# State-space scan on Trainium2: the product with C moved from VectorE to TensorE transposes and scaled ScalarE evictions

**Profile.** One profiled execution on the slowest core, in us unless ns is written; L12 is line 12 of the kernel. 1 busy time (PEld: TensorE's weight loads), 2 busy tenths in 40 slices (PEclk: granted clock), 3 DMA queues, 4 the chain that ended last, 5 costly groups with the idle time before them and its releaser, 6 DMA issues. The chain is left out here.

```text
span 962.7 us, 14423 instructions; the slowest of 8 cores (946.5 to 962.7 us)
## 1 busy us (share of the span) xinstructions
PE 726.9 (76%) x5076; PEld 408.4 (42%) x5076; DVE 608.0 (63%) x1206; ACT 418.6 (43%) x829; POOL 409.5 (43%) x344
## 2 busy tenths in 40 slices
PE   3477777867869998868978798867556566877876
PEld 1011344644423333235756476643223233665465
DVE  4499443543698784068755675457799976646533
ACT  4532122421306656635763476336533423644552
POOL 3276202201202222239931786131796827913821
PEclk9589987977999999989999999889577997999888
DMA  5883000003720000021110011001555510100110
GB/s 149 241 179 88 11 1 22 11 1 90 180 77 26 2 2 2 1 64 23 36 23 7 9 35 33 12 17 47 162 177 163 153 52 15 36 20 12 23 23 12
DMA packets 18502, 53.85 MB, mean 56 GB/s; under 512 B 3983, under 2 KB 6415, under 8 KB 17263
## 3 DMA queue, kind: packets, MB, share of 16 engines
q1 hardware_dynamic: 18431, 52.93, 21.1%
HBM read 44.00 MB, written 1.64 MB: 47 GB/s over the span
## 5 line engine op out<-in xcount | busy, mean ns | idle before, releaser
L1684 DVE TENSOR_REDUCE causal_peak_parts<-psum 128x1 f32<-128x512 f32 (+3 forms) x152 | 91.6, 653 | 16.2 <-PE psum L1512 8.8
L2454 POOL TENSOR_TENSOR arena<-arena,w_minus_half 128x16 f32<-128x16 f32 x27 | 78.6, 2910 | 36.2 <-DVE arena L2307 36.2
L1635 ACT ACTIVATE arena<-psum 128x512 f32<-128x512 f32 (+1 forms) x152 | 74.4, 598 | 42.8 <-PE psum L1543 38.2
L1002 POOL TENSOR_TENSOR arena<-arena 128x1024 f32<-128x1024 f32 (+1 forms) x33 | 74.9, 2284 | 23.7 <-POOLq L701 11.8
L1455 POOL TENSOR_SCALAR_AFFINE_SELECT arena<-arena 128x128 f32<-128x128 f32 (+2 forms) x88 | 30.0, 344 | 126.5 <-ACT arena L1635 123.2
L2197 ACT ACTIVATE arena<-psum,arena 128x128 f32<-128x128 f32 x208 | 56.6, 383 | 56.4 <-DVE arena L2323 56.4
L1943 PE MATMUL psum<-weights_layers,arena 128*128 128x512 f32 x108 | 61.6, 699 | 16.8 <-DVE arena L2296 9.5
L997 ACT ACTIVATE psum<-arena,weights_later 128x1024 f32<-128x1024 f32 x32 | 35.7, 1118 | 58.7 <-DVE arena L1038 58.7
L1509 PE MATMUL psum<-arena 128*128 128x512 bf16 (+3 forms) x192 | 54.8, 329 | 8.3 <-DVE causal_peak_parts L1684 6.3
L1543 PE MATMUL psum<-arena 128*128 128x512 bf16 (+3 forms) x192 | 51.1, 332 | 8.3 <-ACT arena L1635 5.8
L2449 POOL TENSOR_TENSOR arena<-arena 128x1024 f32<-128x1024 f32 x23 | 54.2, 2355 | 6.3 <-DVE arena L2296 6.3
(11 more groups left out here) (363 smaller groups left out, 1727.1 us busy)
## 6 DMA issues: line engine op xcount, KB each, us to landing
arena<-scan_rows_large SPq DMA_DIRECT2D x32, 512.0 KB, 4.5
arena<-scan_rows_small SPq DMA_DIRECT2D x32, 256.0 KB, 5.5
arena<-arena SPq DMA_DIRECT2D x54, 130.0 KB, 2.4
arena<-in_c_pads SPq DMA_DIRECT2D x4, 896.0 KB
arena<-causal_parts SPq DMA_DIRECT2D x18, 192.0 KB
weights_layers<-in_pack_layers SPq DMA_DIRECT2D x1, 3378.0 KB, 21.6
weights_later<-in_pack_later SPq DMA_DIRECT2D x1, 2094.5 KB, 12.0
causal_parts<-arena SPq DMA_DIRECT2D x6, 192.0 KB, 6.1
```

The source lines that it names most:

```text
L1002: pool.tensor_tensor(inputs[i % 4][:, span], lane(k, i % LANES)[:, span], DU[:, i // J, span], ALU.mult).then_inc(input_up.sem, 1)
L1635: act.activation(probs_of(r, kt)[:, heads[0]:heads[0] + len(heads), lo:hi], place, ACT.Exp, scale=SCALE).then_inc(probs.sem, 1)
L1684: dve.tensor_reduce(part[:, heads[0]:heads[0] + len(heads), qt, half:half + 1].rearrange("p h a -> p (h a)"), place[:, 0:len(heads) * size ...
L2454: pool.tensor_tensor(RN[:, s4, :], SS[:, s4, :], k.minus_half[:, 0:2 * HEADS], ALU.pow).then_inc(rn_in.sem, 1)
```

**Timings so far.**

| what | value |
|---|---|
| median of 3 runs | 963.27 us (952.53 to 967.49) |
| the profiled execution: span of its slowest core (6), which is its own time | 962.7 us |
| spans of the eight cores | 946.5 to 962.7 us |
| busy: PE, DVE, ACT, POOL | 76%, 63%, 43%, 43% of the span |
| first scan starts, last scan starts | 682.8 us, 777.9 us |

**Task.**

```python
D_INNER, D_STATE, DT_RANK = 256, 16, 64
h = layernorm(x, ln_g, ln_b)
x_h, res = split(h @ W_in.T, [D_INNER])
x_h = silu(causal_depthwise_conv(x_h, conv_w) + conv_b)
dt, Bm, Cm = split(x_h @ W_x.T, [DT_RANK, DT_RANK + D_STATE])
dt = softplus(dt @ W_dt.T + b_dt)
A = -exp(A_log)
# scan over positions t, state ht: D_INNER x D_STATE
ht = exp(dt_t[..., None] * A) * ht + dt_t[..., None] * Bm_t[:, None, :] * x_t[..., None]
y_t = sum(ht * Cm_t[:, None, :], axis=-1)
y = (y + x_h * D_param) * silu(res)
out = residual + alpha * (y @ W_out.T)
```

**Change tried.** C of the last 512 positions is no longer spread over the partitions. Each step's state, positions 512 to 1,023, is turned by four TensorE transposes so that positions lie on partitions; ScalarE evicts each 128x128 piece with a scale per partition, which is C of that state; four products with the identity as moving operand turn it back and add it up in PSUM. The 132 positions ahead of them stay with VectorE, with C in SBUF, spread by a DMA. The bfloat16 splitting of C, its selection matrix and its DMA go. Preparation and scan share one block, with waits between engines in place of the meeting. The operations that prepare the second run (two additions, two products, one copy) move from GpSimd to VectorE.

Preparation and the block:

```diff
-    prepare(...); scan_large(...)            # each with nc.Block()
+    first = prepare(...)
+    then = scan_large(k, first, ...)
+    with nc.Block() as block:
+        @block.sync
+        def _(sp):
+            first.sync(sp)
+            then.sync(sp)
...
-            remainder(0); second_part(0); third_part(0); remainder(1)
             positive(1)
...
-            pool.tensor_copy(PARTS[0:NPART, of(0)], XT[0:NPART, of(0)]).then_inc(first.sem, 1)
-            pool.tensor_copy(PARTS[0:NPART, of(1)], XT[0:NPART, of(1)]).then_inc(first.sem, 1)
+        sp.dma_start(kept_edge, XT[0:NS, NEEDED:NEEDED + EDGE]).then_inc(stored.sem, 16)
...
+        sp.dma_start(C_EDGE, kept_edge.rearrange("n t -> (n t)").partition_broadcast(P).rearrange("p (n t) -> p n t", n=NS)).then_inc(edge_in.sem, 16)
...
+        for b in range(PER_HALF):
+            of_b = slice(BANK + b * P, BANK + (b + 1) * P)
+            for hf in range(HV):
+                mm = pe.matmul(bank[0][:, NS * b:NS * (b + 1)], U[:, hf, of_b], XW[:, hf, 0:NS], start=hf == 0, stop=hf == HV - 1)
+        mm.then_inc(cols_up.sem, 1)
...
+        dve.tensor_copy(C_COLS, bank[0][:, 0:PER_HALF * NS]).then_inc(cols_in.sem, 1)
```

The scan, TensorE:

```diff
-            def spread_c(i):
-                for c, span in spans:
-                    mm = pe.matmul(bank[2 + c][:, span], sel(i % J), parts(c)[:, span], start=True, stop=True)
+        def turn(i):
+            pe.wait_ge(scanned.sem, scanned.at(i + 1))
+            if i >= 2:
+                pe.wait_ge(scaled.sem, scaled.at(i - 1))
+            for b in range(NB):
+                mm = pe.transpose(time_rows(i, b), state[:, i % 2, BANK + b * P:BANK + (b + 1) * P], k.ident)
+            mm.then_inc(turned.sem, 1)
+        def fold(i):
+            last = i % J == J - 1
+            pe.wait_ge(edged.sem, edged.at(i + 1))
+            pe.matmul(bank[6][:, PRE:], k.ident, W_EDGE[:, i % 2, :], start=False, stop=last, skip_group_check=True)
+            pe.wait_ge(scaled.sem, scaled.at(i + 1))
+            for b in range(NB):
+                mm = pe.matmul(bank[7][:, b * P:(b + 1) * P], weight[:, i % 2, b * P:(b + 1) * P], k.ident, start=False, stop=last, skip_group_check=True)
+            mm.then_inc(folded.sem, 1)
+        own_term(0)
+        turn(0)
+        for i in range(N):
+            if i + 1 < N:
+                turn(i + 1)
+            if i == J:
+                own_term(1)
+            fold(i)
```

ScalarE and VectorE:

```diff
+        def scale(i):
+            act.wait_ge(turned.sem, turned.at(i + 1))
+            if i >= 2:
+                act.wait_ge(folded.sem, folded.at(i - 1))
+            for b in range(NB):
+                c = J * b + i % J
+                hs = act.activation(weight[:, i % 2, b * P:(b + 1) * P], time_rows(i, b), ACT.Copy, scale=C_COLS[:, c:c + 1])
+            hs.then_inc(scaled.sem, 1)
+        decays(0)
+        decays(1)
+        for i in range(N):
+            if i + 2 < N:
+                decays(i + 2)
+            scale(i)
...
-                dve.tensor_tensor(weight[:, i % 2, PRE:], state[:, i % 2, PRE:], two(2)[:, PRE:], ALU.mult).then_inc(weighted.sem, 1)
+            dve.tensor_tensor(W_EDGE[:, i % 2, :], state[:, i % 2, PRE:BANK], C_EDGE[:, i % J, :], ALU.mult).then_inc(edged.sem, 1)
+        def second_run(i):
+            if i == 3:
+                dve.tensor_tensor(RAW[:, 1, :], DELTA[:, 1, 0:BANK], LOG[:, 0:BANK], ALU.add).then_inc(late.sem, 1)
+            elif i == 4:
+                dve.tensor_tensor(DELTA[:, 1, BANK:], DELTA[:, 1, BANK:], LOG[:, BANK:SEQ], ALU.add).then_inc(late.sem, 1)
+            elif i == 6:
+                dve.tensor_tensor(DU[:, 1, 0:BANK], RAW[:, 1, :], U[:, 1, 0:BANK], ALU.mult).then_inc(late.sem, 1)
+            elif i == 8:
+                dve.tensor_tensor(DU[:, 1, BANK:], DELTA[:, 1, BANK:], U[:, 1, BANK:], ALU.mult).then_inc(late.sem, 1)
+            elif i == 10:
+                dve.tensor_copy(DELTA[:, 1, PRE:BANK], RAW[:, 1, PRE:BANK])
+                dve.memset(DELTA[:, 1, PRE - 1:PRE], 0.0)
+            elif i == 11:
+                suffix_sums(dve, RAW[:, 1, :], DELTA[:, 1, :], PRE).then_inc(reached.sem, 1)
```

More of the change, by code:

```diff
@@ L655, in mamba_large, with _ @@
     LOG = k.arena[3][:, 2 * SEQ:3 * SEQ + 2]
-    REST, XT = k.arena6[:, 0:SEQ], k.arena6[:, 2 * SEQ:3 * SEQ]
-    PARTS = k.arena[5].bitcast(BF16)[:, 0:SEQ]
+    XT = k.arena6[:, 2 * SEQ:3 * SEQ]
+    EDGE = BANK - NEEDED
+    mem = ExitStack()
+    C_EDGE = mem.enter_context(nc.sbuf_tensor("m7_edge", [P, NS, EDGE], F32))[:, :, :]
+    C_COLS = k.arena[5][:, 0:PER_HALF * NS]
+    W_EDGE = k.arena[5][:, 128:128 + 2 * EDGE].rearrange("p (s t) -> p s t", s=2)
     kept = nc.dram_tensor("scan_rows_large", (NS, SEQ), F32).ap()
+    kept_edge = nc.dram_tensor("scan_rows_edge", (NS, EDGE), F32).ap()
     def rows(j):
         return [(slice(0, P), kept[j:j + 1].rearrange("a t -> (a t)").partition_broadcast(P))]
[L663 to L666, removed]
+    first = prepare(k, FT, LEFT, TAPS, XW, SW, U, R, DELTA, DU, TMP, RAW, LOG, XT, C_EDGE, C_COLS, HV, ROW, NS, EDGE, kept, kept_edge, rows)
+    then = scan_large(k, first, DELTA, DU, RAW, LOG, U, R, C_EDGE, C_COLS, W_EDGE, rows, [k.arena[5][:, n * SEQ:(n + 1) * SEQ] for n in (2, 3)])
+    with nc.Block() as block:
[3 more added lines that the diff above has]
+            then.sync(sp)
+        @block.tensor
+        def _(pe):
+            first.tensor(pe)
+            then.tensor(pe)
+        @block.scalar
+        def _(act):
+            first.scalar(act)
+            then.scalar(act)
+        @block.vector
+        def _(dve):
+            first.vector(dve)
+            then.vector(dve)
+        @block.gpsimd
+        def _(pool):
+            first.gpsimd(pool)
+            then.gpsimd(pool)
     project_back(k, [R[:, hf, :] for hf in range(HV)], [w["w7_outT"][:, hf, :] for hf in range(HV)], w["alpha"], first=NEEDED // P)
@@ L674, in suffix_sums, with prepare @@
     return dve.tensor_tensor_scan(into[:, count - 2::-1], back, back, 0.0, ALU.add, ALU.max)
[L677 removed]
+def prepare(k, FT, LEFT, TAPS, XW, SW, U, R, DELTA, DU, TMP, RAW, LOG, XT, C_EDGE, C_COLS, HV, ROW, NS, EDGE, kept, kept_edge, rows):
     nc, w, bank, psum = k.nc, k.w, k.bank, k.psum
@@ L920, in prepare, with sync @@
-    for count in (edge, left_edge, normed, weights, negated, taps_up, folded, x_first, x_second, copied):
-        count.passed(1)
-    for count in (x_up, first, rest, mid, done, summed, size, shifted_size):
-        count.passed(2)
-    for count in (turned, left_up, delta_up):
-        count.passed(3)
-    for count in (u_up, right_up, right, d_up, decay, log, d_taken):
-        count.passed(4)
-    left.passed(6)
-    conv.passed(3 * (KC - 1))
-def scan_large(k, DELTA, DU, RAW, LOG, U, R, parts, rows, sel, spare):
-    nc, w, bank = k.nc, k.w, k.bank
-    J, RUNS, LANES = 16, 2, 4
+    def sync(sp):
+        sp.wait_ge(x_first.sem, x_first.at(1))
+        sp.dma_start(kept_edge, XT[0:NS, NEEDED:NEEDED + EDGE]).then_inc(stored.sem, 16)
+        sp.dma_start(kept[:, of(0)], XT[ROW:ROW + NS, of(0)]).then_inc(stored.sem, 16)
+        sp.wait_ge(stored.sem, stored.at(32))
+        sp.dma_start(C_EDGE, kept_edge.rearrange("n t -> (n t)").partition_broadcast(P).rearrange("p (n t) -> p n t", n=NS)).then_inc(edge_in.sem, 16)
+        sp.wait_ge(x_second.sem, x_second.at(1))
+        sp.dma_start(kept[:, of(1)], XT[ROW:ROW + NS, of(1)]).then_inc(stored.sem, 16)
+        sp.wait_ge(stored.sem, stored.at(16 * (HALVES + 1)))
+        for j in range(2):
+            load_lanes(k, sp, j, j, rows)
@@ new lines, in tensor, with turn, project_left, project_right @@
+    def tensor(pe):
+        def turn(c):
+            for j in range(PER_HALF):
+                mm = pe.transpose(place_of("turn", c, 0)[:, P * j:P * (j + 1)], k.ZZ[:, c * PER_HALF + j, :], k.ident)
+            mm.then_inc(turned.sem, 1)
+        def project_left(c, hf):
+            pe.matmul(place_of("left", c, hf), w["w7_inT"][:, hf * P:(hf + 1) * P], FT[:, of(c)], start=True, stop=True).then_inc(left_up.sem, 1)
+        def project_right(c, hf):
+            q, span = HV + hf, gated(c)
+            pe.matmul(place_of("right", c, hf)[:, span], w["w7_inT"][:, q * P:(q + 1) * P], FT[:, of(c)][:, span],
+                      start=True, stop=True).then_inc(right_up.sem, 1)
+        def of_channels(c, hf):
+            mm = pe.matmul(place_of("x", c, 0), XW[:, hf, :], U[:, hf, of(c)], start=hf == 0, stop=hf == HV - 1)
+            if hf == HV - 1:
+                mm.then_inc(x_up.sem, 1)
+        def steps(c, hf):
+            pe.matmul(place_of("d", c, hf), SW[:, hf * P:(hf + 1) * P], XT[:, of(c)], start=True, stop=True).then_inc(d_up.sem, 1)
+        turn(0)
+        turn(1)
+        pe.wait_ge(normed.sem, normed.at(1))
+        project_left(0, 0)
+        project_left(0, 1)
+        project_right(0, 0)
+        project_right(0, 1)
+        pe.wait_ge(turned.sem, turned.at(3))
+        project_left(1, 1)
+        pe.wait_ge(taps_up.sem, taps_up.at(1))
```

(277 more changed lines are left out.)

315 lines of the change are left out of this document (11 added, 304 removed).

**Outcome.** Run time went up by 3.4%.

The changed kernel took 995.0 us (median of 4 runs, 985.09 to 1,024.77) against 964.07 us for the kernel before (median of 4); the ratio of the runs kept is 1.0337, 95% interval 1.0269 to 1.0406. The change is slower; the prediction was 951 us.

A forecast was written before the change was run, and what follows sets the result against it. GpSimd, at 2.35 us per step, was to replace VectorE as the scan's bound. Shorter steps 6.5 to 8 us, moved operations minus 1, GpSimd's lead 2, preparation 3 to 4, given as 12 to 13 together: 951 us, range 937 to 964.

The forecast's parts named there:

- The step that failed: In the scan, VectorE's product with C over the 132 positions left to it was estimated at 0.25 us.
- a suffix sum: Ahead of the second run, VectorE's suffix sum was to stay at 7.10 us.
- VectorE's step without the wait: In the scan, VectorE's time per state step was to fall from 2.66 to about 2.15 us.
- Steps: In the scan, state steps were to come every 2.4 to 2.5 us, with GpSimd the longest at 2.35 us.
- ScalarE's four scaled evictions: In each scan step, four 128x128 evictions were to add 1.1 us, making ScalarE's step 2.2 us.
- TensorE's step: In the scan, TensorE was to need about 1.8 us per step, 3.4 us at half clock.
- The way to a slower kernel: TensorE staying at half clock, plus the three-engine chain: about 22 us more, some 983 us; slower by over 2%: 0.07.
- Preparation: Before the scan, dropping the splitting of C and using one block were to save 3 to 4 us.
- GpSimd's first product: In preparation, one block was to let GpSimd begin 2 us earlier.
- shorter steps: In the scan, 32 steps at 0.2 to 0.25 us less each were to save 6.5 to 8 us.
- the second run's operations: Four additions and products moving from GpSimd to VectorE, 2.5 us, half hidden, were to cost 1 us.
- GpSimd's lead in the suffix sum: During the 7.10 us suffix sum, GpSimd might run three steps ahead, saving 2 us.

**Why the prediction was wrong.**

The prediction was 951 us, 937 to 964; the kernel took 995.0 us.

**The main cause.** In these traces a VectorE instruction that reads two tensors from SBUF does not run beside a GpSimd elementwise instruction that has started: it waits at least for that instruction's end. The change cut VectorE's product with C from 644 positions to 132 and at the same time moved C for them from PSUM to SBUF. The shorter product took 2,216 ns at the median in place of 820; 286 ns is what it takes with that one factor read from PSUM. The 32 of them were busy for 56.8 us, of which 32 x 0.286 = 9.2 us is work and 47.6 us, by this difference, is waiting. With the factor read from PSUM and all else of the change as it was, the kernel took 948.8 us instead of 995.0, 46 us less, and this stage, from the first transpose of preparation to the last product with the gate, 111.5 to 115.1 us instead of 158.3 to 161.0. With the factor alone moved to SBUF in the kernel before, that kernel went from 968.0 to 995.0 us, and its stage from 130.4 to 133.1 us to 158.2 to 160.0.

**Why each step pays.** GpSimd multiplies the inputs of the scan into four buffers. Once all are full it may start a product only when a scan ends and frees one; VectorE's edge product comes 0.23 us later, behind the short decay product. So each step meets a fresh GpSimd instruction and sits out nearly all of it: 2.36 + 1.76 = 4.12 us a step. With GpSimd's instruction cut to half the positions, 1.27 us, the step was 3.04 us.

The Trainium skill, GPSIMD Engine Reference, section "8. Key points", says that GpSimd shares its SBUF interfaces with VectorE and contends with VectorE instructions in a 2-port performance mode or with two SBUF inputs. The traces agree: two SBUF inputs 2,216 ns, one SBUF and one PSUM input 286 ns, and the scan, whose decay lies in PSUM, 1,544 to 1,557 ns with GpSimd busy or idle.

**The step that failed** is the cost of VectorE's product over the positions that stay with it: "What is left, 132 positions, I estimate at 0.25 us". The size was near enough for the work (286 ns); what it left out is the wait, 2.2 us in place of 0.29 at the median. It took a duration from the shape alone and not from where the operands lie. The same prediction held a term that could have shown this: a suffix sum that VectorE does once ahead of the second run, taken at 7.10 us, which "stays". It too reads SBUF twice, and of the two suffix sums in the profile before, the one with GpSimd idle took 0.94 us:

```profile
L674 DVE TENSOR_TENSOR_SCAN arena<-arena x2: 941/4020/7099, 678.4 to 716.7; 128x379 f32<-128x379 f32 x2
```

```profile
713.75 9.25 POOL L1002 TENSOR_TENSOR arena<-arena 128x1024 f32<-128x1024 f32 x4
```

The slow one began at 716.71 us and ended at 723.81, just behind GpSimd's run of four, which ended at 723.00. It was a wait for GpSimd like that of the changed kernel, once in place of 32 times, and was read as a fixed cost. (This one was passed by two more GpSimd instructions; why is open.) After the change it took 0.91 us: it began at 726.41 us with GpSimd idle, and the GpSimd instruction that began at 726.62 us took 2.85 us in place of 2.36. There GpSimd waited.

**The rest of the sum.**
- VectorE's step without the wait was put at 2.15 us: with the factor in PSUM it measured 2.13 us. Steps were put at 2.4 to 2.5 us with GpSimd the longest: they took 2.35 us on the mean, GpSimd's own time.
- ScalarE's four scaled evictions were put at 1.1 us: they took 1.12 to 1.14 us. TensorE's step was put at 1.8 us at full clock and did not bound anything.
- The way to a slower kernel was seen as TensorE at half clock, 3.4 us a step, and a kernel of some 983 us. That the kernel came out slower is no credit to it. Where the steps took 4.12 us (755 to 775 us) TensorE was half busy and its mean granted clock 0.86 (1.00 is 2.4 GHz); its transposes waited for the scan for 59.6 us, and VectorE waited for TensorE ahead of the edge products for 1.9 us in all. With the factor in PSUM the clock was 1.00 from 725 to 745 us.
- Preparation was to lose 3 to 4 us. From its first transpose to the first scan it took 34.1 to 35.9 us over the eight cores before and 32.8 to 35.6 us after, about 1 us less on most. GpSimd's first product came 28.7 to 30.5 us in, in place of 30.9 to 32.7, so nearly 2 us earlier as forecast, but the first scan also waits for VectorE's first suffix sum. That one began only about 1 us earlier (28.7 to 30.4 us in, before 29.7 to 31.5), and on three cores, the slowest among them, GpSimd's earlier start ran into it: it took 2.00 us in place of 0.94. What the splitting of C gave of this was not measured alone.
- The terms as given (shorter steps 6.5 to 8 us, the second run's operations minus 1, GpSimd's lead in the suffix sum 2, preparation 3 to 4) add up to 10.5 to 13 us, not 12 to 13. The design without the wait is worth more, and for other reasons: with the factor in PSUM the kernel took 948.8 against 968.0 us, 19 us less. From first to last scan it took 72.9 to 73.3 us in place of 92.4 to 95.1, 19 to 22 us less where the terms for the scan give 7.5 to 9; 6.1 us of that is the suffix sum, 0.96 us in place of 7.10. The rest was not split up. Had the kernel come out near 951 us, part of it would have been luck. That run leaves C out of 132 positions, and what a kernel takes that gets the right C there and still reads it from PSUM was not tried.

**What to carry to other kernels.**

Before costing a VectorE instruction from its shape, look at where its two tensors lie and whether GpSimd works beside it: with one of them in PSUM it ran free, with both in SBUF it waited for the GpSimd instruction that was running, however short it was itself. A move off PSUM is a change of engine coupling, not only of address. When two instructions of one form and line differ severalfold in time, as 0.94 and 7.10 us here, find out what ran beside the slow one before carrying its duration into a sum.

**What the runs showed of the hardware that was not expected.**

- A wait for GpSimd is counted as busy time of VectorE and appears in no list of waits: a 132-position product shows 2.27 us busy with no idle time before it, and VectorE's window from 755 to 775 us reads 20.00 of 20.00 us. The sign is a duration that varies (284 to 2,283 ns for one form).
- Which engine waits, and how long, depends on when each starts. A product of VectorE that came 0.23 us after the start of a GpSimd instruction took 2.80 us in place of 0.82; one that came 0.33 us before the end of one took 1.05 us. The GpSimd instruction behind it then took 2.93 us in place of 2.35.
- One case does not fit a wait for the running instruction alone. The suffix sum of 7.10 us began at 716.71 us, in a GpSimd instruction that started at 716.06 us, and was not let in when the next two started, at 718.37 and 720.66 us; on all eight cores it took 7.10 to 7.11 us. In the kernel before with its second factor in SBUF the same suffix sum, also in an unbroken run of GpSimd instructions, took 1.61 us. Why it was not let in was not tried.
